# Where the side work of a pipelined attention stage is placed inside its steps

### What does this kernel compute?

```python
# x: (4, 1024, 256), fp32
x = x + 0.5 * ffn(layernorm(x))        # 8 experts, top-256 tokens of each, scattered back
x = x + attn(layernorm(x))             # the stage that the change touches
x = x + 0.5 * ffn(layernorm(x))        # the same experts again

def attn(x):                           # 16 heads of 16
    h = x @ W1 + b1                    # q, k, v of every head
    w = q @ k.T / 4                    # per head, causal mask
    a = softmax(w) @ v
    return a @ Wp + bp

def ffn(x):
    probs = softmax(x @ gate_w)        # the gate
    top_p, top_idx = top_k(probs.T, 256)
    y = gelu(x[top_idx] @ w1) @ w2 * top_p
    return zeros.at[top_idx].add(y)
```

### What was edited?

A set's `beside` steps move from the end of that set into the middle of the next one, behind its first score pair and its first share of maxima, ahead of its second score pair. Only the steps of a group's last set stay at its end. No step is added or taken away.

```diff
@@ -1478,6 +1478,8 @@
             yield "scores", g, i, 0
             for m in halves(share[:cut]):
                 yield ("max", g + 1) + m
+            if i:
+                yield "beside", g, i - 1
             yield "scores", g, i, 1
             if i == 0 and opens:
                 yield "top", g, 1
@@ -1502,7 +1504,8 @@
                 yield "stack", g + 2
             if ahead and i == N - 1 and g not in OPENED:
                 yield "top", g + 1, 1
-            yield "beside", g, i
+            if i == N - 1:
+                yield "beside", g, i
 
     def once(steps, beside):
```

### What does the profiler show before the change?

One profiled execution on the slowest core, in us unless ns is written; L12 is line 12 of the kernel. 1 busy time (PEld: TensorE's weight loads), 2 busy tenths in 40 slices (PEclk: granted clock), 3 DMA queues, 4 the chain that ended last, 5 costly groups with the idle time before them and its releaser, 6 DMA issues. The chain is left out here.

```text
span 1685.8 us, 30464 instructions
## 1 busy us (share of the span) xinstructions
PE 1478.3 (88%) x11008; PEld 1080.3 (64%) x11040; DVE 1124.0 (67%) x2980; ACT 911.5 (54%) x2098; POOL 491.1 (29%) x453
## 2 busy tenths in 40 slices
PE   3499999999976888888888888988778999999996
PEld 2378899999964444454345444543347888999996
DVE  7677765567526687687767676776747777556661
ACT  1065665676640566545555465446436665656673
POOL 2123544454440121111211121112112443544453
PEclk8589999999987999999999799998779999999998
DMA  6344545464323343335333334133005544545452
GB/s 226 115 152 113 151 115 140 106 169 124 86 26 63 70 107 64 64 88 139 65 64 89 99 71 90 45 101 65 26 14 170 145 117 111 126 97 141 117 126 26
DMA packets 102595, 169.50 MB, mean 101 GB/s; under 512 B 11056, under 2 KB 83632, under 8 KB 99504
## 3 DMA queue, kind: packets, MB, share of 16 engines
q1 hardware_dynamic: 77872, 133.46, 28.8%
q0 software_dynamic: 24576, 34.10, 11.4%
HBM read 121.91 MB, written 49.55 MB: 102 GB/s over the span
## 5 line engine op out<-in xcount | busy, mean ns | idle before, releaser
L1941 ACT ACTIVATE expo_a<-bankB_a 128x512 f32<-128x512 f32 (+3 forms) x768 | 335.2, 489 | 297.0 <-PE bankB_a L1848 289.0
L2036 DVE TENSOR_REDUCE pieces_a<-bankA_a 128x1 f32<-128x512 f32 (+2 forms) x576 | 360.7, 682 | 82.5 <-PE bankA_a L1828 81.5
L1172 DVE TENSOR_TENSOR h_lo<-act_f,h_hi 128x512 fp32r<-128x512 f32 x256 | 176.8, 691 | 230.7 <-ACT h_hi L1127 230.1
L1125 ACT ACTIVATE act_f<-up 128x512 f32<-128x512 f32 x256 | 155.3, 607 | 281.9 <-PE up L1015 280.8
L1032 PE MATMUL down<-w_hi,h_hi 128*128 128x256 f32 x1024 | 293.5, 287 | 0.0
L1032 PE MATMUL down<-w_lo,h_hi 128*128 128x256 f32 x1024 | 289.3, 282 | 0.0
L1032 PE MATMUL down<-w_hi,h_lo 128*128 128x256 f32 x1024 | 289.2, 282 | 0.0
L1728 POOL TENSOR_SCALAR_AFFINE_SELECT expo_a<-expo_a 128x512 f32<-128x512 f32 x128 | 81.9, 640 | 559.2 <-ACT expo_a L1941 559.2
L1848 PE MATMUL bankB_a<-sq_a,sk_a 64*128 64x512 f32 (+3 forms) x768 | 174.9, 451 | 53.9 <-ACT expo_a L1941 52.3
L1015 PE MATMUL up<-xs_hi,w_hi 128*128 128x512 f32 x512 | 210.0, 410 | 4.2 <-DVE xs_lo L1150 3.7
L1015 PE MATMUL up<-xs_lo,w_hi 128*128 128x512 f32 x512 | 203.4, 397 | 0.0
(11 more groups left out here) (239 smaller groups left out, 2104.1 us busy)
## 6 DMA issues: line engine op xcount, KB each, us to landing
w_in<-in_L_ffn_w_dram SPq DMA_DIRECT2D x60, 1024.0 KB, 5.5
table<-row_n SPq DMA_DIRECT2D x8, 1056.0 KB, 5.4
row_n<-x SPq DMA_DIRECT2D x8, 1024.0 KB, 12.2
sq_a<-q_rows SPq DMA_DIRECT2D x30, 256.0 KB, 5.5
sk_a<-k_rows SPq DMA_DIRECT2D x30, 256.0 KB, 8.0
xin<-in_L_attn_x_dram SPq DMA_DIRECT2D x4, 1024.0 KB, 9.5
out_dram<-row_n SPq DMA_DIRECT2D x4, 1024.0 KB, 7.6
q_rows<-qk_hi_a SPq DMA_DIRECT2D x15, 256.0 KB
```

What stands on the lines that cost most here:

```text
L1125: act.activation(act_f[:, j % 2, :], up[:, j % 2, :], ACT.Gelu)
L1172: dve.tensor_tensor(h_lo[:, k % HR, :], act_f[:, j % 2, :], h_hi[:, k % HR, :].bitcast(F32), ALU.subtract).then_inc(h_ready, 1)
L1941: ringB.emptied(act.activation(ex[:, i % NX, 2 * x + p, 0:HALF - cols(i)], bankB[:, bank_of(score_bank(g, b, i, p), x), 0:HALF - cols(i)], ...
L2036: ringA.emptied(dve.tensor_reduce(to.rearrange("p h q -> p q h"), bankA[:, k, :].rearrange("p (q h n) -> p q h n", q=len(qts), h=len(ps)), ...
```

### What were the times without the change?

| what | before |
|---|---|
| median of three runs | 1679.38 us |
| the profiled execution, its own time | 1687.56 us |
| its span | 1685.8 us |
| TensorE busy (PE) | 1478.3 us, 88% |
| VectorE busy (DVE) | 1124.0 us, 67% |
| ScalarE busy (ACT) | 911.5 us, 54% |
| attention, three batches in the loop (595 to 1110 us of the span): PE busy | 447.0 of 515 us |
| attention, last batch (1110 to 1250 us): PE busy, granted clock | 115.66 of 140 us, 0.83 |

### What did the forecast say?

TensorE was taken to set the pace in attention, busy 447.0 of 515 us in the looped batches. Covered waits less the layernorm loss, 9.5 + 4.5 + 2 - 3 = 13 us saved, gave 1666 us, between 1655 and 1679.

### Faster or slower?

Change in run time: -1.5%.

The kernel took 1655.99 us (median of four runs, 1648.53 to 1674.32) where the kernel before took 1679.68 us. The ratio is 0.9851, with a 95% interval of 0.9821 to 0.9881; the run at 1674.32 us, which had the lowest granted clock of the four (0.935 against 0.941 to 0.947), counts as slow and is left out of the ratio.

A forecast was written before the change was run, and what follows sets the result against it.

The forecast's parts named there:

- Waits of the looped batches: Second score pair's waits for exponentials: seven set middles a batch times 0.45 us, 3.2 us a batch, 9.5 us saved in three.
- Waits of the last batch: Of 25 waits standing for 12.7 us in the last batch, nine were expected to be covered, 4.5 us saved.
- The waits around the projection's transposes: Transposes come half a set later; waits for attention output (2.0 us) and banks (1.8 us) shrink about 2 us together.
- The layernorm chain at a batch's end: TensorE's 2.82 us wait for VectorE there stays or grows by some 1 us a batch, 3 us lost.
- The sum: Over the kernel, covered waits less the layernorm loss: 9.5 + 4.5 + 2 - 3 = 13 us saved.
- a danger behind long waits: VectorE empties shared banks later; new waits slow TensorE's clock, three stretches at some 7 us, 1687 us; slower had chance 0.08.

### Why was the prediction right in kind and too small?

The prediction took the gain to be the waits that the moved work covers, and left everything else as it was. The main cause is what it named: TensorE work that stood at a set's end now fills the time in which the second score pair waits for ScalarE. In the looped batches these waits came to 36.4, 36.7 and 34.8 us in three executions with the steps at their old places there, and to 28.3 and 28.1 us in two with the new ones. That is some 15 of the 25 us: from the looped batches on TensorE's idle time fell by 15.1 us. What the sum had no term for is TensorE's clock, which rose as well; why it rose is not shown.

- *Waits of the looped batches, 21 of them, 9.5 us.* Right in the main: between the two profiles they fell from 36.4 us in 89 waits to 28.3 us in 69, so 20 waits and 8.1 us. With the new places in the looped batches alone the kernel took 1664.44 us against 1679.15 us.
- *Waits of the last batch, nine of them, 4.5 us.* Right as a time, not as a count: from 12.7 us in 25 waits to 7.8 us in 20, so five waits and 4.9 us. With the last batch alone changed the kernel took 1672.22 us.
- *The waits around the projection's transposes, 2 us.* Too small: 2.0 and 1.8 us before, gone after, 3.8 us.
- *The layernorm chain at a batch's end, 3 us worse.* The mechanism was right, VectorE keeps its order and TensorE arrives earlier; the size was 4.6 us (8.5 to 13.1).
- *The sum, 13 us.* As idle time it is sound: its four terms came to 12.2 us, and TensorE's idle time fell by 15.1 us from the looped batches on (over the whole span by 16.8 us, but 1.7 us of that lie ahead of anything that was changed). The failed step is "No work is added, so the sum is the waits that get covered": it took the time of the work itself as unchanged because the work was. The same 11008 instructions took 15.9 us less busy time in that pair of executions, because the granted clock of the span rose from 0.931 to 0.944. The prediction knew the clock only as a danger behind long waits.

How much of the 25 us is clock can only be estimated, as it differs between executions. Twice the missing clock share times the span is the time at half speed: 217 us before (mean of 14 runs) and 185 us after (mean of three, taken on another occasion), 32 us fewer; with the fourth run, at 1674.32 us, 193 us and 24 fewer. Over the other 41 runs of all six kernels, runs of one kernel differ by about 0.3 us of span for each us at half speed. So the clock is worth some 7 to 10 us by this estimate, and the other 15 to 18 us are covered waits, which fits the 15.1 us of idle time. The Trainium skill, "TensorE: Matmul & The Clock Gate", section "Terms", takes the penalty to be the throttled time times the missing clock share, here one half. By that, as an estimate, the 32 us would be worth 16 us, more than these runs show. Part of the time at half speed TensorE waits anyway, which may be why; no run tests it.

Do short gaps hold the clock down, so that filling them raises it? In part the runs say so: with useless products put into such gaps of the last batch, and no step moved, the kernel took 1673.14 us instead of 1679.15, with a mean clock of 0.943 instead of 0.935; with useless products in the looped batches the mean clock was 0.942. The Trainium skill describes such a clock in "TensorE: Matmul & The Clock Gate", section "A second HAM failure mode: psum-queue depth-cycling": a kernel that cycles through PSUM banks leaves TensorE so many short idle gaps that its clock swings between half and full speed. This case's rows have the gaps (before, the second score pair waited on a ring of three banks 114 times, by 0.43 us) and the swings, but do not show that the one makes the other. Three rows speak against it:

- In the kernel before, the clock fell to half (1.2 of 2.4 GHz) in a 1.98 us wait ahead of the last group and stayed there for 30 us, with waits of 0.38 to 0.69 us in each set. Then it was full from 1228.3 to 1243 us, with four more such waits of 0.48 to 0.75 us.
- With the steps of the last batch alone moved, the idle time of that group was 3.4 us, and its clock 0.68 as before.
- In the looped batches the time at half speed fell from some 30 to 10 us at the three batch ends, where TensorE waits for the layernorm and the row maxima, and only from 24 to 21 us in the rest, where nearly all of the filled gaps are; with the looped batches alone changed, to 17 and 24 us. With useless products in the gaps the rest did have less, 10 us, but in an execution with an untouched loop it had 14 us, so such differences can be chance.

What stays open is why the clock rose. One reading is the wait for the row maxima at a batch end: in three executions where it was 1.38 to 1.39 us the batch ends had 24 to 30 us at half speed, in three where it was 0.86 to 0.89 us they had 10 to 17 us. No run changes that wait alone. Nor does a better clock suffice: a useless product in eleven middles of each looped batch raised the loop's clock from 0.95 to 0.98, and the kernel still took 1682.76 us, since the products held banks that the row maxima wanted (waits for those from 8.9 to 16.5 us).

### What carries over to other kernels?

In an engine-bound pipeline look for the place where the bounding engine itself waits, and put independent work of that engine there rather than where it is convenient in the loop; summing the waits that become covered gives the lower part of the gain. Then ask for the granted clock stage by stage: time at half speed can change though no work is added, and here it changed most at the batch ends and not in the gaps that were filled. Compare several runs before a single profile's clock is believed; idle time in an untouched stretch agreed within 1 us between executions, busy time only within 6 us.

### What did the hardware show that was not expected?

- The granted clock can be as low as 0.68 over 47.3 us in which TensorE is busy 38.55 us, with gaps of 0.38 to 0.75 us in the sets and one of 1.92 us at the end: it was half for the first 27 us of that stretch and full for the next 15, with the short gaps in both.
- A longer wait did not cost more clock: in the execution after, the half-speed stretch behind a 4.37 us wait was gone after the 16 transposes (3.47 us), while before, behind 2.82 us, the same 16 took 3.68 us and the granted clock was 0.59 over the ten us from 930 us on.
- The same program met different clocks: 14 runs of the kernel before had mean clocks from 0.928 to 0.941 and took 1673.86 to 1687.08 us.
